# End of the recurrence and its transposes moved earlier in the turn of a four-stage block kernel

**Profiler page.** The page is one execution under the profiler, slowest core; times in us unless marked ns, Lnnn a source line. Parts: engine busy times, 40 slices in busy tenths (PEclk is TensorE's granted clock), DMA queues, the critical chain, the costliest instruction groups (busy, mean ns, idle before and its releaser), DMA issues.

```text
span 733.7 us, 13037 instructions
## 1 busy us (share of the span) xinstructions
PE 699.6 (95%) x4548; PEld 597.3 (81%) x4548; DVE 526.0 (72%) x983; ACT 372.6 (51%) x710; POOL 354.3 (48%) x362
## 2 busy tenths in 40 slices
PE   7898889999999999999999999999999999998996
PEld 6786777788878888888878888888878888787785
DVE  3878397785777678885787678886777668798432
ACT  5557524654467535754457544754457544623331
POOL 3005303473537355473637455472646455285354
PEclk9999999999999999999999999999999999999999
DMA  8141000110112011110012011110012010021111
GB/s 292 34 125 56 1 29 1 60 44 15 29 59 88 14 44 59 57 46 14 29 57 86 15 43 57 44 57 14 29 57 79 22 38 34 14 60 44 59 63 52
DMA packets 31875, 37.04 MB, mean 50 GB/s; under 512 B 2958, under 2 KB 23140, under 8 KB 31844
## 3 DMA queue, kind: packets, MB, share of 16 engines
q1 hardware_dynamic: 31844, 36.63, 15.9%
HBM read 32.30 MB, written 4.33 MB: 50 GB/s over the span
## 4 chain that ended last, share of the span: by engine, by line
PE 69%; DVE 7%; POOL 4%; issue 3%; ACT 1%; POOLq 0%; DVEq 0%; ACTq 0%
PE gate_ps L504 18%; PE sums L504 17%; PE up_ps L504 16%; PE transit L504 9%; PE transit L496 3%; POOL hid_l L1211 2%; POOL act_sb L1220 2%; PE transit L593 2%; PE transit L613 2%; PE transit L637 1%; DVE wk L1498 1%; DVE act_sb L1463 1%; ACT hid_h L994 1%; DVE act_sb L1465 1%; PE transit L624 1%
## 5 line engine op out<-in xcount | busy, mean ns | idle before, releaser
L1211 POOL TENSOR_TENSOR hid_l<-act_sb,hid_h 128x512 fp32r<-128x512 f32 x120 | 163.9, 1365 | 182.5 <-ACT hid_h L994 182.5
L1463 DVE SCALAR_TENSOR_TENSOR act_sb<-act_sb,gate_ps 128x512 f32<-128x512 f32 (+1 forms) x128 | 86.6, 677 | 110.6 <-ACT act_sb L976 110.6
L994 ACT ACTIVATE hid_h<-act_sb 128x512 fp32r<-128x512 f32 (+1 forms) x128 | 80.5, 629 | 99.8 <-POOL act_sb L1220 80.7
L1220 POOL TENSOR_TENSOR act_sb<-act_sb,late 128x512 f32<-128x512 f32 x64 | 94.8, 1481 | 56.2 <-DVE act_sb L1465 53.5
L504 PE MATMUL sums<-down_h,hid_h 128*128 128x256 f32 x320 | 91.4, 286 | 3.8 <-POOL hid_l L1211 3.8
L504 PE MATMUL sums<-down_h,hid_l 128*128 128x256 f32 x320 | 90.2, 282 | 0.0
L504 PE MATMUL sums<-down_l,hid_h 128*128 128x256 f32 x320 | 90.2, 282 | 0.0
L1465 DVE TENSOR_TENSOR act_sb<-act_sb,up_ps 128x512 f32<-128x512 f32 x120 | 82.4, 687 | 4.1
L976 ACT ACTIVATE act_sb<-gate_ps 128x512 f32<-128x512 f32 x80 | 47.3, 591 | 72.5 <-PE up_ps L504 61.2
L504 PEld LDWEIGHTS sums<-down_h,hid_h 128*128 128x128 f32 x320 | 60.6, 189 | 8.4 <-issue 5.5
L504 PEld LDWEIGHTS sums<-down_l,hid_h 128*128 128x128 f32 x320 | 60.8, 190 | 2.0
(11 more groups left out here) (209 smaller groups left out, 1714.0 us busy)
## 6 DMA issues: line engine op xcount, KB each, us to landing
late<-combine_rows SPq DMA_DIRECT2D x64, 256.0 KB, 3.1
ctx_tok<-in_ctx SPq DMA_DIRECT2D x8, 512.0 KB, 4.0
xa<-in_x SPq DMA_DIRECT2D x7, 512.0 KB, 3.4
out_x<-late SPq DMA_DIRECT2D x7, 512.0 KB, 3.2
wk<-in_L_ffn_w SPq DMA_DIRECT2D x2, 682.0 KB
late<-in_L_ffn_w_down SPq DMA_DIRECT2D x1, 1024.0 KB, 7.0
wk<-in_L_ffn_w_gate SPq DMA_DIRECT2D x2, 512.0 KB, 4.6
wk<-in_L_ffn_w_up SPq DMA_DIRECT2D x2, 512.0 KB, 4.8
```

Of the source, the lines that this page charges most:

```text
L994: nc.scalar.activation(hid_h[0:n, pos], act_sb[0:n, pos], ACT.Copy).then_inc(hid_h_set, 1)
L1211: nc.gpsimd.tensor_tensor(hid_l[:, pos], act_sb[:, pos], hid_h[:, pos].bitcast(F32), ALU.subtract).then_inc(hid_l_set, 1)
L1220: nc.gpsimd.tensor_tensor(act_sb[:, pos], act_sb[:, pos], comb_sb[:, pos], ALU.mult).then_inc(weighted, 1)
L1463: nc.vector.scalar_tensor_tensor(mine, mine, 1.0, gate_ps[pos][0:hidden_rows(chunk)], ALU.add, ALU.mult).then_inc(gated_one, 1)
```

**Timings so far.**

| what | value |
|---|---|
| median of 3 runs | 734.71 us (734.57 to 738.12) |
| profiled execution | 735.49 us, span 733.7 us |
| granted TensorE clock over the span | 0.995 |
| busy PE, DVE, ACT, POOL | 699.6, 526.0, 372.6, 354.3 us |
| share of PE in the chain that ended last | 69% |
| one division of half a recurrence tile (DVE L1498, x32) | 1.73 us |
| a turn with all three stages, from one to the next (402.51 to 485.45 us) | 82.94 us |

**Computes.**

```python
x = x + tanh(g_xattn[0]) * attention(layernorm(x), ctx)        # 64 own keys beside 64 of the context, softmax, wo
x = x + tanh(g_ffn[0])   * ternary_ffn(layernorm(x))           # silu(h1) * h3, hidden width 682, weights in -s, 0, s
x = x + tanh(g_xattn[1]) * wkv(w, u, layernorm(x), ctx)        # recurrence over the 64 positions of a sequence:
    # y = (A * p + E * vt) / (A * q + E); p, q decay by w from step to step
x = x + tanh(g_ffn[1])   * mixture(layernorm(x))               # 2 shared chunks, 8 experts, the best 2 weighted
```

**Change tried.** Only the order of instructions on each engine changes, and only in `turn`, for turns with a recurrence stage; `SECOND` is written out so that turn 1 keeps its order.

- VectorE: the denominator of the second half, its two divisions, the numerator and both quotients move to before chunk 5's gate, around the row maximum of the softmax. The recurrence's addition to the rows and their statistics move behind the gate of M chunk 6. The low parts of z3 move behind the gate of dense (A) chunk 2. The mixture's sums stay between the gates of dense chunks 0 and 1, now without the recurrence's addition ahead of them.
- TensorE: the transposes of y stand between the up products of M chunks 6 and 7, not behind dense chunk 1; those of z3 behind the up product of dense chunk 0, not between those of dense chunks 4 and 5.
- ScalarE: the normalisation for z3 stands before M chunk 9, its high parts behind dense chunk 1.
- GpSimd: the row factors of that norm stand behind M chunk 6.

```diff
--- before.py
+++ after.py
@@ -30,12 +30,14 @@
 TRANSIT = [
     ("A", "ctxT0"), ("A", "ctxT1"), ("M", "combT"), ("W", "z2T0"), ("W", "z2T1"), ("A", "z0T0"), ("A", "z0T1"),
     ("A", "q0"), ("A", "q1"), ("A", "k0"), ("A", "k1"), ("A", "u0"), ("A", "u1"), ("A", "v0"), ("A", "v1"),
-    ("A", "scores"), ("A", "pT"), ("A", "wo0"), ("A", "wo1"), ("A", "z1T0"), ("A", "z1T1"), ("W", "yT0"), ("W", "yT1"),
+    ("A", "scores"), ("A", "pT"), ("A", "wo0"), ("A", "wo1"), ("W", "yT0"), ("W", "yT1"), ("A", "z1T0"), ("A", "z1T1"),
     ("W", "z3T0"), ("W", "z3T1"), ("W", "route"), ("W", "logits"),
 ]
 
 SECOND = [("A", "ctxT0"), ("A", "ctxT1"), ("A", "z0T0"), ("A", "z0T1"), ("A", "q0"), ("A", "q1"), ("A", "k0"), ("A", "k1"),
-          ("A", "u0"), ("A", "u1"), ("W", "z2T0"), ("W", "z2T1"), ("A", "v0"), ("A", "v1")] + TRANSIT[TRANSIT.index(("A", "scores")):]
+          ("A", "u0"), ("A", "u1"), ("W", "z2T0"), ("W", "z2T1"), ("A", "v0"), ("A", "v1"),
+          ("A", "scores"), ("A", "pT"), ("A", "wo0"), ("A", "wo1"), ("A", "z1T0"), ("A", "z1T1"), ("W", "yT0"), ("W", "yT1"),
+          ("W", "z3T0"), ("W", "z3T1"), ("W", "route"), ("W", "logits")]
 
 CHUNKS = [("M", c) for c in range(10)] + [("A", c) for c in range(6)]
 
@@ -748,6 +750,8 @@
                     keep_clock(3)
                 attend(t)
                 m_up(6)
+                if w:
+                    y_T(t)
                 m_up(7)
                 m_down(5)
                 m_up(8)
@@ -760,18 +764,16 @@
                 if first:
                     keep_clock(6)
                 f_up(0)
+                if w:
+                    z_T(t, "W", "z3T", zw_row, 2)
                 m_down(8)
                 f_up(1)
-                if w:
-                    y_T(t)
                 m_down(9)
                 f_up(2)
                 if first:
                     context_T(t1)
                 f_up(3)
                 f_up(4)
-                if w:
-                    z_T(t, "W", "z3T", zw_row, 2)
                 f_up(5)
                 if first:
                     z_T(t1, "A", "z0T", za_row, 1)
@@ -1064,6 +1066,8 @@
                 m_chunk(7)
                 m_chunk(8)
                 high_parts(t, "A", "z1T", za_h, za_h_set)
+                if w:
+                    normalise(t, "W", 2, x2, zw_row, rstd_w, shift_w)
                 if first:
                     high("gate")
                 m_chunk(9)
@@ -1073,19 +1077,17 @@
                     act.wait_ge(tern_set, 3)
                 f_chunk(0)
                 f_chunk(1)
+                if w:
+                    high_parts(t, "W", "z3T", zm_h, zm_h_set)
                 if first:
                     high("up")
                 f_chunk(2)
                 if first:
                     context_T(t1)
                 f_chunk(3)
-                if w:
-                    normalise(t, "W", 2, x2, zw_row, rstd_w, shift_w)
                 f_chunk(4)
                 if first:
                     normalise(t1, "A", 1, attention_rows(t1), za_row, rstd_a, shift_a)
-                if w:
-                    high_parts(t, "W", "z3T", zm_h, zm_h_set)
                 high_hidden(t, ("A", HC - 2))
                 squash(t, ("A", HC - 1))
                 if w:
@@ -1250,6 +1252,8 @@
                 row_factors(t, "A", 2, mv_a, nmean_a, var_a, rstd_a, shift_a)
                 m_weigh(6)
                 m_low(6)
+                if w:
+                    row_factors(t, "W", 2, mv_w, nmean_w, var_w, rstd_w, shift_w)
                 m_weigh(7)
                 m_low(7)
                 m_weigh(8)
@@ -1257,8 +1261,6 @@
                 m_weigh(9)
                 m_low(9)
                 for c in range(HC - 1):
-                    if w and c == 2:
-                        row_factors(t, "W", 2, mv_w, nmean_w, var_w, rstd_w, shift_w)
                     if t.fixed and t.i == 0 and c == 3:
                         row_factors(Turn(1, NB, True), "A", 1, mv_a, nmean_a, var_a, rstd_a, shift_a)
                     low_hidden(t, ("A", c))
@@ -1579,41 +1581,40 @@
                     scan_values(t, 1)
                     divide(t, 0, 0)
                     divide(t, 0, 1)
+                    add_to_sum(t, 1)
+                    divide(t, 1, 0)
+                    divide(t, 1, 1)
                 if first:
                     ternary_scales()
                     ternary_weights(0, 1)
                 row_max(t)
+                if w:
+                    add_to_values(t, 1)
+                    quotient(t, 0)
+                    quotient(t, 1)
                 m_gate(5)
                 row_scale(t)
                 if first:
                     gate_gains()
                     ternary_weights(2)
-                if w:
-                    quotient(t, 0)
                 add_attention(t)
                 wait_taken(dve, t, "A", "wo0", "wo1")
                 statistics(t, "A", 2, xa, bn_a, mv_a)
                 m_gate(6)
+                if w:
+                    add_recurrence(t)
+                    wait_taken(dve, t, "W", "yT0", "yT1")
+                    statistics(t, "W", 2, x2, bn_w, mv_w)
                 if first:
                     dve.wait_ge(shift_done["A"], t.count("A", 2, 2))
                     fade_rows()
                 m_gate(7)
-                if w:
-                    add_to_sum(t, 1)
-                    divide(t, 1, 0)
                 m_gate(8)
                 low_parts(t, "A", "z1T", za_h, za_l, za_h_set, KH, 2 * KH)
                 if first:
                     low("down")
-                if w:
-                    add_to_values(t, 1)
                 m_gate(9)
-                if w:
-                    divide(t, 1, 1)
-                    quotient(t, 1)
                 gate(t, ("A", 0))
-                if w:
-                    add_recurrence(t)
                 if m:
                     add_sums(t, "M", gain_m[:, 0:1], x3, out_row)
                 gate(t, ("A", 1))
@@ -1622,16 +1623,13 @@
                     gate(t, ("A", 2))
                     dve.wait_ge(x_in, t1.count("A", 16, 16))
                     statistics(t1, "A", 1, attention_rows(t1), bn_a, mv_a)
-                if w:
-                    wait_taken(dve, t, "W", "yT0", "yT1")
-                    statistics(t, "W", 2, x2, bn_w, mv_w)
                 for c in range(3 if first else 2, HC - 1):
                     gate(t, ("A", c))
+                    if w and c == 2:
+                        low_parts(t, "W", "z3T", zm_h, zm_l, zm_h_set, 0, KH)
                 if first:
                     low("up")
                     scan_slots()
-                if w:
-                    low_parts(t, "W", "z3T", zm_h, zm_l, zm_h_set, 0, KH)
                 gate(t, ("A", HC - 1))
                 low_tail(t)
                 if first:
```

**Forecast.** The prediction took TensorE as the limit in six turns. Plus 0.79 less 0.5 us gave net 0.3 a turn, 1.8 over six; with a softmax slip of 0.1 to 0.2 and row factors 0.3, it forecast 736.8 us, 733.2 to 740.2.

**Effect.** Run time stayed within half a per cent, up by 0.43%.

The changed kernel takes 738.56 us (median of 22 runs, 736.22 to 742.09) against 734.75 us for the kernel before (22 runs). The ratio is 1.0043 with a 95% interval of 1.0032 to 1.0055: slower by 0.4%, within the half per cent that the prediction named as the likeliest outcome. The traced span grew from 733.7 to 735.9 us.

The account below looks back on a forecast made before the run.

Parts of the forecast that it names:

- 1.8 us forecast for them: Six steady turns: 0.79 us more wait less 0.5 us off the chain, net plus 0.3 us a turn, 1.8 us over six.
- reordering was to win at most about 0.6 us a turn: TensorE, busy 82.35 of 82.94 us in a steady turn: reordering can win some 0.6 us a turn, 3.5 us in all.
- moving the z3 transposes forward: TensorE between up products of dense chunks 4 and 5: filler taken out of the serial chain, wait grows by 0.79 us.
- the wait at the last down product: End of turn, TensorE waiting for VectorE's low part of the short last chunk: 0.48 us, to grow by 0.79 us.
- the gain from the shorter ScalarE tail: ScalarE before the tanh of chunk 4: normalisation and z3 high parts gone, estimated 0.5 us off the chain.
- only the first path: Behind chunk 4's up product: tanh, gate, high part of chunk 4, the same of chunk 5, then the low part.
- a later softmax: VectorE's divisions and denominator fill its idle 4.17 us almost exactly, so the softmax may slip by 0.1 to 0.2 us.
- GpSimd's row factors: Between chunks 6 and 7 they make low parts there somewhat later, priced at 0.3 us over six turns.
- The strongest case on the other side: Shorter ScalarE and VectorE queues close the 0.48 us wait, none opens: minus 2.9 us, 731.8 us; chance of faster 0.07.

**Why the prediction was right, and where a step of it failed.**

The forecast was 736.8 us, 2.1 us more than before, within 733.2 to 740.2 us and with no change beyond half a per cent as the likeliest outcome. Measured were 738.56 us, 3.8 us or 0.4% more.

**The main cause.** The change took the z3 transposes, 0.79 us of TensorE work, out of a stretch in which TensorE has to wait for a serial chain anyway, and put them where TensorE is the limit. The stretch lies between the up product of dense chunk 4 and the last down product, that of the short chunk 5. In it the other engines run two paths that join in ScalarE's high part of chunk 5, behind which come its low part on VectorE and the last down product:

- from the tanh of chunk 4 through its gate and high part to the tanh and gate of chunk 5;
- from the same tanh, behind which the high part of chunk 3 stands in ScalarE's order, through GpSimd's low part and TensorE's down product of chunk 3 and the router's matmuls to ScalarE's copy of the router's sums, which stands ahead of the high part of chunk 5.

TensorE has too little work to cover that. With the transposes and the two copies behind them (the z3 block) put back, and everything else of the change kept, the kernel took 733.92 us in place of 738.56 us, with a ratio to the kernel before of 0.9976 (0.9953 to 1.0). With two products that nobody reads added in the stretch of the changed kernel, it took 738.55 us: work is free there. The block that was put back holds the copies on ScalarE and VectorE too; that not they but the transposes cost the time is read from the trace of the changed kernel, where TensorE waits in a turn at two down products in that stretch only (0.87 and 0.46 us).

How the terms add up can be read from two lengths: the stretch from the issue of chunk 4's last up matmul to the start of the last down product, and the rest of a steady turn.

| kernel | that stretch, us | filler in it | steady turn, us | rest of the turn, us |
|---|---|---|---|---|
| before | 7.39 | z3 transposes, 0.79 | 82.93 | 75.54 |
| the change | 7.07 | none | 83.42 | 76.35 |
| the change, z3 block put back | 7.07 | z3 transposes, 0.79 | 82.58 | 75.51 |
| the change, router ahead of chunk 3's down product | 6.76 | none | 83.11 | 76.35 |
| the change, dummy matmuls in the gap | 7.06 | dummies, 0.4 to 0.6 | 83.41 | 76.35 |

In the changed kernel the stretch has the same length with and without filler, so its length is the chain's. It is shorter only with the router ahead of chunk 3's down product, which takes the router out of the second path. The rest of the turn is 0.81 to 0.84 us longer where the transposes stand in it. The change therefore costs 0.81 us a turn there and gains 0.32 us in the stretch: 0.49 us net, 2.9 us over six turns, of the 3.8 us between the medians. That is 1.1 us more in the steady turns than the 1.8 us forecast for them. The remaining 0.9 us is not explained by the steady turns and stays open; single runs of one kernel differ by more than that. The traces of the kernels with the router moved and with the dummies hold 0.9 us more between the scores products of turns 1 and 2 (79.21 and 79.25 us, against 78.34 us before and 78.32 us after the change), with a wait of 0.85 us at turn 1's transposes of y; whether the runs around the changed kernel's median have it is not shown.

**Point by point.** TensorE was busy for all but 0.59 us of a turn, so reordering was to win at most about 0.6 us a turn. That held: the best order tried, with only the z3 block put back, won 0.35 us.

That moving the z3 transposes forward takes 0.79 us of filler out of the chain's end and makes the turn longer by it was right in mechanism and size (0.81 us). The place was not: the prediction let the wait at the last down product grow. That wait stayed (0.46 us for 0.48 us), and a new one of 0.87 us opened at the down product of chunk 3, which waits for the low part on the second path. With the router's matmuls put ahead of it, the wait moved to the next two down products, and 0.31 us a turn came back, in a kernel of 736.86 us: by about so much the second path had ended behind the first.

The mis-sized term is the gain from the shorter ScalarE tail, estimated at 0.5 us and measured at 0.32 us. It lies where the normalisation stood: the tanh of chunk 4 starts 0.44 us and not 0.76 us behind the last up matmul (no run moved the normalisation alone). Moving the z3 high and low parts out of the tail gave nothing, since the stretch is 7.07 us with them early or late. The prediction named only the first path. There the move did help: from the start of chunk 4's tanh to the end of chunk 5's gate it took 4.99 us with the z3 block put back and 4.80 us without. But the second path ended later, and it was untouched: from that tanh to the last down product it took 6.63 us before, after the change, with the z3 block put back and with the dummies, and 6.33 us only with the router moved. So the net loss came out at 0.49 us a turn for the 0.3 us forecast.

The smaller terms, 0.1 to 0.2 us for a later softmax and 0.3 us in all for GpSimd's row factors, were zero. The softmax did not slip: from the start of the scores product to the transposes of the probabilities it took 4.85 us before (416.67 to 421.52) and 4.84 us after (417.56 to 422.40), and the divisions moved ahead of the row maximum left VectorE idle for 0.25 us there. GpSimd's row factors between the mixture's chunks opened no wait on TensorE. The rest of the turn, 75.54 us before and 75.51 us with only the z3 block back, shows both to be free.

The strongest case on the other side was that freer ScalarE and VectorE would close the 0.48 us wait at the last down product and open no other. It did not occur: the wait stayed at 0.46 us, another opened, and of all that was freed only the 0.32 us ahead of the tanh of chunk 4 reached the chain.

**On reading the busy share.** TensorE's busy time in a steady turn fell from 82.34 us before to 82.05 us after, with 537 matmuls in both. The Trainium skill, Perfetto Trace Analysis, Tensor Engine Instruction, says that the end of a matmul in a profile is a model and not an observation. The trace agrees, in that some small gaps count as busy: before the change, the down product of chunk 3 started 0.47 us behind the matmul ahead of it (460.24 to 460.71), where the matmuls ahead of that had started 0.23 us apart, and the trace counts no wait there. Gaps are better read from the starts of matmuls, as in the table.

**What to carry to other kernels.**

On an engine that is the limit over most of a loop, look for the short stretch where it waits for a serial chain, and regard what stands there as free: here, taking 0.79 us of work out of it lengthened the rest of the loop by 0.81 us, although the other engines got room. Shorten the chain itself (here by 0.32 us a turn, at the normalisation that stood ahead of a tanh) and leave the filler where it is; that order took 733.92 us against 734.73 us, a gain at the edge of what the runs can tell. Follow the chain through every engine's own order: here a copy of the router's sums ahead of the last high part put the router on it, worth 0.31 us a turn. A repeated wait names the first instruction in order that is stopped, which need not be all that sets the length: swapping other ready work into the gap, or filling it with dummy work, tells how much of it is.

**What was unexpected.**

A TensorE gap that the trace counts as 0.87 us took in added matmuls with a row of 0.60 us without any change of the turn (83.41 us for 83.42 us), and shrank by 0.44 us only.
